# Loading the adjacency matrix in pairs of tiles, storing from ScalarE's queue and keeping the target row in device memory, in a four-layer graph kernel

## The edit

Layer one now loads two neighbouring tiles at a time (512 rows of 1024 columns, 2 MB, in two issues of 1 MB each; each row of a block is 4 KB in one piece) into one of three slots of `pairs`, which lies over the memory of `ring` and of the former `dst_row`. The first pair comes as two separate tiles, followed by groups one and two of `x`; the other groups of `x` follow the second pair. The stores of the transposed matrix are issued by ScalarE, two per tile, behind its eviction of a later unit, each waiting for its half to be complete. The target row is no longer kept on chip: ScalarE makes it for one group in one partition (`dst_out`), stores it to `kept_dst`, and in layer two loads it to all partitions (`dst_t`) a group ahead; its early copy to PSUM moves from unit 8 to unit 12. In layer one the steps of the gate chain from `to_nodes` to `hT` are at one unit later. Layer one's loop over the groups is written out for TensorE, ScalarE and SyncE.

```diff
@@ -27,6 +27,7 @@
     ATANH_MAX = 0.5 * math.log((1.0 + TOP) / (1.0 - TOP))
     DBUFS = 4
     WBUFS, PBUFS, POOL_P = 16, 8, 2
+    PAIRS = 3
     L0, L1, L2, L3 = range(4)
     AGG = {L0: 0, L2: 1, L3: 2}
 
@@ -59,7 +60,10 @@
             pass
         t_hi2 = sb("t_hi2", [P, LAG, C], F32R)
         t_lo2 = sb("t_lo2", [P, LAG, C], F32R)
-        dst_row = sb("dst_row", [P, N])
+        with nc.sbuf_tensor("pairs", [P, PAIRS, B, 2 * C], F32) as pairs:
+            pass
+        spare = sb("spare", [P, 2 * B, C])
+        ring = sb("ring", [P, SLOTS, B, C])
         kept = nc.dram_tensor("kept", [GROUPS * TILES * P, B * C], F32, kind="Internal").ap()
         with nc.sbuf_tensor("hyp_hi", [P, BLOCKS, D], F32R) as hyp_hi:
             pass
@@ -75,7 +79,9 @@
         q_all = sb("q_all", [P, BLOCKS])
 
 
-        ring = sb("ring", [P, SLOTS, B, C])
+        dst_t = sb("dst_t", [P, C])
+        dst_out = sb("dst_out", [1, C])
+        kept_dst = nc.dram_tensor("kept_dst", [GROUPS, C], F32, kind="Internal").ap()
         junk = sb("junk", [P, 2, C], mybir.dt.bfloat16)
 
 
@@ -135,8 +141,8 @@
         GRU_AT = {
             "hidden": (LAG, 0), "acc": (LAG - 2, 0), "msg": (5, 1), "relu": (6, 5), "rz": (8, 3), "hn": (9, 4),
             "r_tanh": (9, 8), "z_tanh": (10, 9), "r": (10, 10), "rh": (11, 11), "in": (11, 6),
-            "npre": (12, 13), "n": (14, 14), "mix": (15, 15), "mixed": (16, 16), "to_nodes": (19, 13), "x_new": (20, 19),
-            "keep_x": (21, 20), "stats": (21, 19), "norm": (24, 21), "hT": (27, 18), "h_t": (28, 24), "proj": (30, 21),
+            "npre": (12, 13), "n": (14, 14), "mix": (15, 15), "mixed": (16, 16), "to_nodes": (20, 13), "x_new": (21, 19),
+            "keep_x": (22, 20), "stats": (22, 19), "norm": (25, 21), "hT": (28, 18), "h_t": (28, 24), "proj": (30, 21),
             "exps": (31, 26), "att_src": (31, 28)}
 
         WEIGHTS_AT = 12
@@ -157,7 +163,7 @@
                 tails[layer](e, at + span * (back - 1))
 
         def due(step, e, jb):
-            return jb == GRU_AT[step][isinstance(e, int)]
+            return jb == GRU_AT[step][isinstance(e, int) and e == GROUPS - 1]
 
         def nodes(ps):
             return ps[:, :].rearrange("p (b d) -> p b d", b=B)
@@ -199,6 +205,9 @@
         row_summed, last_summed = sem("row_summed"), sem("last_summed")
         t_ready, hi_ready, lo_ready = sem("t_ready"), sem("hi_ready"), sem("lo_ready")
         dst_ready, dst_early_ready = sem("dst_ready"), sem("dst_early_ready")
+        dst_kept, dst_in = sem("dst_kept"), sem("dst_in")
+        first_in = [sem("first_tile_in"), sem("second_tile_in")]
+        pair_in = [sem(f"pair_in{i}") for i in range(PAIRS)]
         w_made, p_made, pool_p_made, att_mm = sem("w_made"), sem("p_made"), sem("pool_p_made"), sem("att_mm")
         den_mm, q_ready = sem("den_mm"), sem("q_ready")
         half_made = [sem("first_half_made"), sem("second_half_made")]
@@ -234,11 +243,21 @@
 
         block = ctx.enter_context(nc.Block())
 
-        def passes(engine, body, apart=False):
+        def pair(n):
+            return pairs[:, (n + 2) % PAIRS, :, :]
+
+        def pair_loads(n):
+            return 32 * (n // PAIRS + (n % PAIRS > 0))
+
+        def passes(engine, body, apart=False, written_out=()):
 
 
             for p in (L0, L1):
                 body(p, 0, True)
+                if p in written_out:
+                    for g in range(1, GROUPS):
+                        body(p, g, False)
+                    continue
                 last = GROUPS - (apart and p == L1)
                 with engine.Fori(1, last) as g:
                     body(p, g, False)
@@ -254,25 +273,37 @@
             def load_x(b):
                 sp.dma_start(grp(x_all, b), x[b * C:(b + 1) * C, :].rearrange("(b p) d -> p b d", p=P)).then_inc(x_in[(b + 1) // 2], 16)
 
-            def store(g, k, half):
-
-                n = g * TILES + k
-                sp.wait_ge(half_made[half], 2 * (n + 1))
-                sp.dma_start(kept_tile(g, k)[:, 2 * half:2 * half + 2, :],
-                             t_out[:, k % 2, 2 * half:2 * half + 2, :]).then_inc(kept_out[2 * (k % 2) + half], 16)
+            def first_body(g, first):
+
+                for m in range(TILES // 2):
+                    n = g * (TILES // 2) + m
+                    rows = adj[g * C:(g + 1) * C, 2 * m * C:(2 * m + 2) * C].rearrange("(b p) c -> p b c", p=P)
+                    landed = pair_in[n % PAIRS]
+                    if n == 0:
+                        for c in range(2):
+                            sp.dma_start(pair(n)[:, :, c * C:(c + 1) * C], rows[:, :, c * C:(c + 1) * C]).then_inc(first_in[c], 16)
+                    elif n < PAIRS:
+                        for c in range(0, B, 2):
+                            sp.dma_start(pair(n)[:, c:c + 2, :], rows[:, c:c + 2, :]).then_inc(landed, 16)
+                    else:
+                        sp.wait_ge(hi_ready, (n - PAIRS + 1) * 2 * B)
+                        sp.dma_start(pair(n)[:, 0:2, :], rows[:, 0:2, :]).then_inc(landed, 16)
+                        sp.dma_start(pair(n)[:, 2:4, :], rows[:, 2:4, :]).then_inc(landed, 16)
+                    if n < 2:
+                        for b in range(3 if n else 1, GROUPS if n else 3):
+                            load_x(b)
 
             def body(p, g, first):
+                if p == L0:
+                    first_body(g, first)
+                    return
                 for k in range(TILES):
                     s, wrap = k % SLOTS, k < SLOTS
-                    storing = p == L0 and not (first and wrap) or p == L1 and first and wrap
-                    at = (g, k - SLOTS) if k >= SLOTS else ((GROUPS if p == L1 else g) - 1, k + SLOTS)
-                    if storing:
-                        store(*at, 0)
 
                     q = p - 1 if first and wrap else p
                     done = (TILES * GROUPS if first and wrap else TILES * g) + k - SLOTS + 1
                     if q == L0:
-                        sp.wait_ge(hi_ready, done * B)
+                        sp.wait_ge(hi_ready, GROUPS * BLOCKS - (2 - k // 2) * 2 * B)
                     elif q in (L2, L3):
                         sp.wait_ge(tile_done, (AGG[q] - 1) * GROUPS * TILES + done)
                     elif q == L1:
@@ -286,23 +317,23 @@
                     if p in (L2, L3):
                         sp.dma_start(ring[:, s, :, :], kept_tile(g, k)).then_inc(adj_in[s], 16)
                     else:
-                        row, col = (k, g) if p == L1 else (g, k)
-                        tile = adj[bass.ds(row * C, C), bass.ds(col * C, C)]
+                        tile = adj[bass.ds(k * C, C), bass.ds(g * C, C)]
                         sp.dma_start(ring[:, s, :, :], tile.rearrange("(b p) c -> p b c", p=P)).then_inc(adj_in[s], 16)
-                    if storing:
-                        store(*at, 1)
-                    if p == L0 and first and k < GROUPS // 2:
-
-                        for b in range(2 * k + 1, min(2 * k + 3, GROUPS)):
-                            load_x(b)
-
             sp.sem_inc(out_stored, 16)
             load_x(0)
-            passes(sp, body, apart=True)
+            passes(sp, body, apart=True, written_out=(L0,))
             sp.wait_ge(out_stored, 16 * (GROUPS + 1))
 
+        def pair_arrived(engine, g, k):
+
+            n = g * (TILES // 2) + k // 2
+            if n == 0:
+                engine.wait_ge(first_in[k], 16)
+            else:
+                engine.wait_ge(pair_in[n % PAIRS], pair_loads(n))
+
         def tile_arrived(engine, p, g, k):
-            engine.wait_ge(adj_in[k % SLOTS], 16 * ((p * GROUPS + g) * (TILES // SLOTS) + k // SLOTS + 1))
+            engine.wait_ge(adj_in[k % SLOTS], 16 * (((p - L1) * GROUPS + g) * (TILES // SLOTS) + k // SLOTS + 1))
 
 
         @block.tensor
@@ -402,7 +433,7 @@
             def products(g, jb):
 
                 pe.wait_ge(lo_ready, g * BLOCKS + jb + 1)
-                if jb == 0 and not isinstance(g, int):
+                if jb == 0 and g > 0:
                     pe.wait_ge(acc_free, g)
                 if jb % B == 0 and (jb == BLOCKS - LAG or isinstance(g, int) and g == 0):
                     pe.wait_ge(src_ready, jb // B + 1)
@@ -511,22 +542,22 @@
                         products(g, jb - LAG)
                     elif not first:
                         products(g - 1, BLOCKS - LAG + jb)
-                    if jb % B == 0:
-                        tile_arrived(pe, p, g, jb // B)
+                    if jb % (2 * B) == 0 or first and jb == B:
+                        pair_arrived(pe, g, jb // B)
+                    natural, c = pair(g * (TILES // 2) + jb // (2 * B)), jb % (2 * B) * P
                     for b in range(B):
-                        last = nc.tensor.transpose(t_ps[jb % LAG][:, b * P:(b + 1) * P],
-                                                   ring[:, (jb // B) % SLOTS, b, (jb % B) * P:(jb % B + 1) * P], ident[:, :])
```

(57 more changed lines are left out.)

## The computation

```python
def _layernorm(x, axis=-1, eps=1e-05):
    m = jnp.mean(x, axis=axis, keepdims=True)
    v = jnp.var(x, axis=axis, keepdims=True)
    return (x - m) / jnp.sqrt(v + eps)

# layer one (a gated recurrent cell)
agg = adj @ states
msg = jax.nn.relu(agg @ W_msg.T + b_msg)
return _gru_cell(msg, states, W_ih, W_hh, b_ih, b_hh)
# in _gru_cell: gi = msg @ W_ih.T + b_ih; gh = states @ W_hh.T + b_hh
#   r = sigmoid(i_r + h_r); z = sigmoid(i_z + h_z)
#   n = tanh(i_n + r * h_n); return (1.0 - z) * n + z * h

# layer two (attention)
H = x @ weight.T
alpha_src = jnp.sum(H * att_src[0], axis=-1)
alpha_dst = jnp.sum(H * att_dst[0], axis=-1)
C = alpha_src[None, :] + alpha_dst[:, None]
Tau = adj_matrix.T * jnp.exp(jnp.maximum(0.2 * C, C))
att_weights = Tau / jnp.sum(Tau, axis=1, keepdims=True)
Z = adj_matrix.T * att_weights @ H

# layer three (graph convolution)
adj_hat = adj + jnp.eye(n, dtype=adj.dtype)
d_inv_sqrt = (jnp.sum(adj_hat, axis=1) + 1e-08) ** (-0.5)
support = d_inv_sqrt[:, None] * adj_hat * d_inv_sqrt[None, :]
out = jnp.matmul(jnp.matmul(support, x), weight)
return jax.nn.relu(out)

# layer four (hyperbolic): adj @ (gamma * XW), divided by adj @ (gamma - 1), then scaled by the row sums of adj
...

# the stack: four times
h = jnp.maximum(_layernorm(x, axis=-1), 0.0)
x = x + _L0_gnn_ref(h, adj, ...)
```

## Where the time went without the edit

| | |
|---|---|
| median of 3 runs | 1241.52 us (1238.56 to 1242.31) |
| time of the profiled execution | 1239.03 us |
| its span in the profile | 1237.2 us |
| TensorE busy | 1175.2 us (95%) |
| VectorE busy | 875.6 us (71%) |
| ScalarE busy | 770.7 us (62%) |
| GpSimd busy | 463.9 us (37%) |
| DMA | 341.06 MB, mean 276 GB/s |

### One profiled run, no edit

The page is one execution under the profiler, slowest core; times in us unless marked ns, Lnnn a source line. Parts: engine busy times, 40 slices in busy tenths (PEclk is TensorE's granted clock), DMA queues, the critical chain, the costliest instruction groups (busy, mean ns, idle before and its releaser), DMA issues.

```text
span 1237.2 us, 19147 instructions
## 1 busy us (share of the span) xinstructions
PE 1175.2 (95%) x5420; PEld 708.4 (57%) x5420; DVE 875.6 (71%) x1694; ACT 770.7 (62%) x1660; POOL 463.9 (37%) x397
## 2 busy tenths in 40 slices
PE   5999999999999899999999999999998999999995
PEld 4777777777777433333333346666665555565653
DVE  5665656656656899888989846667777677777774
ACT  5866676666666656666656334556655666667763
POOL 4644534434444456555565741222222200000000
PEclk8999999999999999999999999999999999999998
DMA  9999999999999767667676658888888477777771
GB/s 320 314 360 350 349 339 344 338 357 340 339 337 349 234 204 234 212 211 236 207 245 216 210 207 310 299 311 310 311 297 294 170 254 268 254 260 258 261 265 52
DMA packets 115557, 341.06 MB, mean 276 GB/s; under 512 B 7728, under 2 KB 17200, under 8 KB 99120
## 3 DMA queue, kind: packets, MB, share of 16 engines
q1 hardware_dynamic: 108672, 337.67, 79.7%
q10 hardware_dynamic: 6832, 2.76, 0.8%
HBM read 271.19 MB, written 69.21 MB: 275 GB/s over the span
## 4 chain that ended last, share of the span: by engine, by line
PE 38%; issue 22%; ACT 1%; POOL 1%; DVE 1%; POOLq 1%; DMA 0%; DVEq 0%; ACTq 0%
PE acc_ps L480 17%; PE t_ps L435 8%; PE t_ps L488 5%; PE t_ps L457 2%; PE t_ps L458 2%; PE t_ps L462 2%; PE e L322 1%; ACT split_hi_t L704 1%; PE e L383 1%; POOLq L1167 0%; PE e L390 0%; DMA ring<-kept 0%; POOL sc L1200 0%; ACT junk L621 0%; DVE h_new L813 0%
## 5 line engine op out<-in xcount | busy, mean ns | idle before, releaser
L1041 DVE TENSOR_TENSOR split_lo_t<-ring,split_hi_t 128x1024 fp32r<-128x1024 f32 (+1 forms) x128 | 225.9, 1766 | 119.9 <-PE t_ps L462 81.3
L1098 DVE TENSOR_TENSOR t_lo<-t_ps,t_hi 128x512 fp32r<-128x512 f32 x256 | 171.9, 687 | 145.8 <-ACT t_hi L778 145.5
L704 ACT ACTIVATE split_hi_t<-ring 128x1024 fp32r<-128x1024 f32 (+1 forms) x128 | 190.1, 1486 | 134.9 <-DMA ring<-kept 134.6
L480 PE MATMUL acc_ps<-att_p,nat_a 128*128 128x512 f32 x512 | 239.2, 605 | 2.7 <-POOL att_p L1256 1.6
L1223 POOL TENSOR_TENSOR t_out<-t_hi,t_lo 128x512 f32<-128x512 f32 x128 | 167.2, 1307 | 198.4 <-DVE t_lo L1098 186.6
L1256 POOL TENSOR_TENSOR att_p<-att_w,ring 128x512 f32<-128x512 f32 x128 | 163.2, 1292 | 120.5 <-PE acc_ps L480 54.4
L480 PEld LDWEIGHTS acc_ps<-att_p,nat_a 128*128 128x128 f32 x512 | 91.2, 189 | 143.4 <-issue 110.4
L1089 DVE SCALAR_TENSOR_TENSOR att_w<-t_ps,exp_ms,ring 128x512 f32<-128x512 f32 x252 | 171.6, 739 | 0.0
L778 ACT ACTIVATE t_hi<-t_ps 128x512 fp32r<-128x512 f32 x256 | 148.7, 602 | 35.5 <-PE t_ps L517 33.3
L517 PE MATMUL t_ps<-ident,ring 128*128 128x128 f32 x1024 | 156.9, 278 | 8.2 <-DMA ring<-in_adj_dram 8.2
L517 PEld LDWEIGHTS t_ps<-ident,ring 128*128 128x128 f32 x1024 | 130.8, 144 | 43.9 <-issue 9.2
(11 more groups left out here) (176 smaller groups left out, 1699.9 us busy)
## 6 DMA issues: line engine op xcount, KB each, us to landing
ring<-in_adj_dram SPq DMA_DIRECT2D x128, 1024.0 KB, 6.9
ring<-kept SPq DMA_DIRECT2D x128, 1024.0 KB, 4.8
kept<-t_out SPq DMA_DIRECT2D x128, 512.0 KB, 8.1
x_all<-in_x_dram SPq DMA_DIRECT2D x8, 256.0 KB, 8.8
out_dram<-x_new ACTq DMA_DIRECT2D x8, 256.0 KB, 5.4
w_nat<-in_L_gnn_W_ih_dram ACTq DMA_DIRECT2D x1, 192.0 KB, 4.7
w_nat<-in_L_gnn_W_hh_dram ACTq DMA_DIRECT2D x1, 192.0 KB, 6.6
w_nat<-in_L_gnn_W_msg_dram ACTq DMA_DIRECT2D x1, 64.0 KB, 3.1
```

The costliest lines, as they stand in the source:

```text
L480: nc.tensor.matmul(acc_ps[:, :], nat_a[:, jb, :], att_p[:, jb % PBUFS, :], start=jb == 0, stop=jb == BLOCKS - 1).then_inc(att_mm, 1)
L704: nc.scalar.activation(split_hi_t[:, k % 4, 0:SPLIT[p], :], ring[:, k % SLOTS, B - SPLIT[p]:B, :], ACT.Copy).then_inc(split_hi, 1)
L1041: nc.vector.tensor_tensor(split_lo_slot(p, k), ring[:, k % SLOTS, B - SPLIT[p]:B, :], split_hi_t[:, k % 4, 0:SPLIT[p], :].bitcast(F32), AL ...
L1098: nc.vector.tensor_tensor(t_lo[:, jb % LAG, :], t_ps[jb % LAG][:, :], t_hi[:, jb % LAG, :].bitcast(F32), ALU.subtract).then_inc(lo_ready, 1)
```

## Forecast, written ahead of the run

The prediction took TensorE to set layer one's pace, with 15.0 us of waits at two transposes; 11.5 us won less 3, 2 and 1 us lost made 5.5 us won, 1236 us, range 1226 to 1246 us.

## On the chip

Change in run time: +1.3%.

The change made the kernel slower: 1254.44 us (median of 4 runs, 1252.85 to 1258.93) beside 1241.29 us (4 runs), a ratio of 1.0129 with a 95% interval of 1.0103 to 1.0155. The profiled execution took 1252.85 us, with a span of 1250.9 us.

A forecast was written before the change was run, and what follows sets the result against it.

The forecast's parts named there:

- The sum: Whole kernel: 11.5 us won less 3, 2 and 1 us lost gives 5.5 us won, 1236 us.
- the 11.5 us: Layer one: the gain entered in the sum, from 10 to 13 of 15.0 us of TensorE's waits at two transposes.
- the 2 us for the stores: Near a group's end in layer one: 2 us allowed in all for ScalarE issuing the stores.
- TensorE sets the pace and waits for no tile.: Layer one, 150 to 200 us: TensorE busy 46.78 of 50 us, none of its repeated waits for a loaded tile.
- Late `x` costs about 3 us.: Start of layer one: groups one and two of x come behind a second tile, 1 MB more, about 3 us lost.
- ScalarE's 128 stores are an issue of 0.45 us each, 2 us in all.: Layer one: issuing costs ScalarE some 7 us per group of 50; 2 us in all allowed near a group's end.
- The way to the other side.: Seven group ends: ScalarE, waiting for GpSimd's halves, over a microsecond behind at each; with later start 1247 us; slower: chance 0.20.
- 10 to 13 of the 15.0 us of TensorE's waits are won.: Layer one's gate chain: waits of 9.3 us (normalised rows) and 5.7 us (gate's output), 10 to 13 us won.
- Stores on a queue of their own should land sooner, which frees part of that.: Layer one: stores no longer behind 1 MB loads land sooner, easing ScalarE's 39.2 us of waits and part of TensorE's 9.3.
- 1 us for the target row.: Layer two: the target row's way through device memory costs 1 us.

## Looking back

### Why the prediction was wrong

**The main cause.** The loss is made in the first of layer one's eight groups, which ends 11.4 us late of a loss of 12.0 us up to layer two's second group. It has two parts. ScalarE, which now issues the stores, waits in order for GpSimd's halves in front of the normalisation of the next rows of `x`: with only the first group's stores given back to SyncE, that group ends 6.3 us earlier. And `x` comes behind more of the matrix: with only its early order restored the group ends 4.1 us earlier, and with only that order changed in the kernel before it ends 4.6 us later (1243.64 beside 1238.65 us). With both undone 9.7 of the 11.4 us are back and the kernel takes 1244.48 beside 1238.53 us, a ratio of 1.0062 in place of 1.0129.

**What is left.** That last kernel is still 3.7 us late at layer two's second group. Of these, 1.3 were there from its first product, since its first tile arrived late in that execution; 1.4 lie where the stores pass from SyncE to ScalarE, which the undoing edit itself brought in; 0.4 are the first group's and 0.6 the later groups', each too small to tell from one execution. Another 1.7 us lie in layer four, where the granted clock fell behind a wait of 1.6 us for VectorE. The same was seen with only the order of `x` changed, and not in two of the other kernels, so it is not the change's own; what sets it off was not found.

**The sum.** The prediction added 11.5 us won and 3, 2 and 1 us lost (late `x`, ScalarE's stores, the target row), 5.5 us faster in all. Two terms failed. By size the worst is the 11.5 us: nothing was won. What made the kernel slower is the 2 us for the stores, which cost 6.3 us in the first group alone.

**TensorE sets the pace and waits for no tile.** Right, and unchanged: it is busy 47.90 of 50 us between 150 and 200 us. But it was read from the steady groups. The start has another limit, a chain from the landing of `x` over VectorE's moments (mean and variance), GpSimd's root and ScalarE's normalisation to the first products, and there the DMA engines were at only 0.71 between 30 and 60 us.

**Late `x` costs about 3 us.** The mechanism was right, and at layer two's second group so is the size: 3.0 us came back with `x` early, and 3.2 were lost with only `x` late. At the end of the first group it is 4.1 to 4.6 us, so the agreement is in part luck. The 3 us were the 1 MB ahead of groups one and two of `x`. Groups three and four came behind the second pair as well, another 2 MB, and VectorE, which blocks in order on their moments, held the second product step: it began at 25.12 us and not at 20.23, 4.9 us late, where the first was 2.2 us late.

**ScalarE's 128 stores are an issue of 0.45 us each, 2 us in all.** Here the mechanism failed: the prediction priced the issue and, in its sum, left out the wait in front of it. The issue is even cheaper, 0.33 to 0.35 us. SyncE had nothing else to do while it waited; ScalarE had the next rows to normalise. In the first group it stood idle for 5.49 us up to a store's issue at 28.71 us, since GpSimd itself had waited 4.23 us for VectorE's moments before it could add that half; and TensorE waited 5.01 us at 47.09 us for the transposed weights (`w_t`), which ScalarE copies. The kernel before waited 2.6 us there. With only `x` early the wait was still 5.01 us; with only the stores back on SyncE it was 2.7. The Trainium skill has the rule behind it ("PSUM — Partial Sum Buffer", section "Engine vs sequencer instructions"): the queues of ScalarE, VectorE and GpSimd are strictly first in, first out. This trace agrees, with those 5.49 us.

**The way to the other side.** The prediction named this engine and this wait as its strongest rival, at 1247 us, but put the damage at the ends of the seven later groups. Those groups and layer two's first cost 0.6 us in all; the first group, where GpSimd is late, cost 11.4.

**10 to 13 of the 15.0 us of TensorE's waits are won.** None of it reached the time. The 5.7 us at the gate's output went away and 3.5 us came back at `h_new`, the new rows' normalisation (9.3 to 12.8 us), and 1.7 us as short waits for `t_lo` behind the first group (0.7 to 2.4 us). In the kernel before, the shift by one unit alone did the same (11.8 us at `h_new`) and made the stretch from the first group's end to layer two's second group 2.1 us longer. A reason can be seen in the normalisation: at unit 24 it came before GpSimd had a new remainder to add, and at unit 25 it comes while GpSimd adds. The four instructions of a group took 1.11 us before, and with the shift alone 2.11 us in every group; one of them took up to 345 ns before and up to 1348 ns then. One such group, after the change:

```profile
160.97 2.51 POOL L1282 TENSOR_TENSOR t_out<-t_hi,t_lo 128x512 f32<-128x512 f32 x2
161.28 2.80 DVE L870 TENSOR_SCALAR h_new<-x_new,mv,rstd 128x128 f32<-128x128 f32 x4
164.11 0.43 DVE L873 TENSOR_SCALAR h_new<-h_new 128x512 f32<-128x512 f32 x1
...
164.59 0.66 PE L353 MATMUL e<-ident,h_new 128*128 128x128 f32 x4 [1.88 <-DVE h_new L873]
```

Four instructions that took 1.11 us before take 2.80 us beside GpSimd's two additions, and TensorE waits 1.88 us. The Trainium skill describes it ("SBUF — State Buffer", section "Who interferes with whom"): VectorE in a two-port mode, which `tensor_scalar` can enter, and GpSimd take a shared pair of ports for a whole instruction, and the other one blocks. The longest of the four, 1.30 us in this group, is its own 0.34 us and 0.96 us more, less than one GpSimd addition of 1.29 us, which agrees; no run shows by itself in which mode these instructions ran.

The collision is not the only link. With the normalisation put back to unit 24 in the changed kernel, the four instructions took 1.37 to 2.07 us, so it was shorter and not gone; the waits for `h_new` fell to 4.9 us, 6.7 us came up at the next step of the chain, ScalarE's copy `h_t`, and the time stayed at 1254.14 us.

**Stores on a queue of their own should land sooner, which frees part of that.** They landed sooner, 7.0 instead of 8.3 us at the median in the groups behind the first, though rows of 4 KB came with it and the two were not tried apart. ScalarE's waits for them went from 39.2 to 3.6 us. But ScalarE got 23.6 us of waits for GpSimd after the first group in exchange (19.6 before `t_out` and 4.0 before the row sums), and TensorE's time shows no gain from the one or the other.

**1 us for the target row.** From the first `den_s` to the last transposes of `nat_b` in layer three the changed kernel lost nothing (478.2 to 939.2 us beside 466.2 to 927.3 us, 461.0 and 461.1). In layer one ScalarE waited 3.0 us for its own result because of the row; no run took the row out by itself.

### What to carry to other kernels

A DMA that waits for another engine's result belongs on a queue with nothing to do meanwhile; its price on a compute engine is not the issue (0.33 us here) but the wait in order ahead of work that others need (5.49 us once, about 6 us in the first group). Read the first group of a pipeline by itself, since it is not limited by what limits the steady ones, and order its first loads by who blocks on them. A step that is moved by one unit changes its neighbours on the shared engines, so waits that are found on one engine are not a sum to be won: look at what runs beside the step at its new place, and at the next link of the chain.

### What the runs showed of the hardware

- VectorE's `tensor_scalar` on 128 x 128 fp32 took 337 to 345 ns where no GpSimd addition ran beside it, and up to 1348 ns beside one of 1.29 us.
- In layer four TensorE stood idle for 1.64 and 2.01 us within 5 us, and the granted clock then had a mean of 0.76 of its 2.4 GHz level over 5 us; products took 0.63 us. With waits of 0.18 and 2.01 us at the same place it stayed at 1.00, and they took 0.40 us. Over layer four this is 1.7 us.
- Loads in rows of 4 KB and stores on a second queue did not raise the steady flow: 347 GB/s at a DMA share of 0.95 between 150 and 200 us, beside 344 GB/s at 1.00. The DMA engines had a little room left and nearly the same flow.
